# First and last block of a graph-transformer stack: where the 8-bit mask is made, when loads are queued, when the scores are spread

**Trace summary.** How to read it: one execution, slowest core, us unless ns; L and a number is a source line. 1 busy time by engine, 2 the same in 40 slices (tenths; PEclk the granted TensorE clock), 3 DMA queues, 4 the chain that set the end, 5 groups by cost and what they waited for, 6 DMA issues and landing times. The chain is left out here.

```text
span 2185.2 us, 40030 instructions
## 1 busy us (share of the span) xinstructions
PE 1950.9 (89%) x11697; PEld 1733.9 (79%) x11697; DVE 1844.3 (84%) x6399; ACT 1408.8 (64%) x2696; POOL 219.4 (10%) x184
## 2 busy tenths in 40 slices
PE   6999799999999899999999988998999777877774
PEld 5888698888888888888888777877888666766663
DVE  4777788888888988888888899999998767789997
ACT  3777566667766566766666665665665566666675
POOL 1111100000000000000000011111111010000000
PEclk8998799999999999999999999999999899989997
DMA  5566411110112211111111221121121255533332
GB/s 171 196 212 216 157 54 64 60 62 37 60 63 78 90 64 46 51 62 62 63 68 51 92 77 67 62 80 62 62 82 61 87 200 204 207 119 135 125 125 77
DMA packets 103033, 213.78 MB, mean 98 GB/s; under 512 B 7906, under 2 KB 65296, under 8 KB 102928
## 3 DMA queue, kind: packets, MB, share of 16 engines
q1 hardware_dynamic: 102928, 212.52, 26.6%
HBM read 52.06 MB, written 16.78 MB: 32 GB/s over the span
## 5 line engine op out<-in xcount | busy, mean ns | idle before, releaser
L545 ACT ACTIVATE act<-bank,vec 128x512 f32<-128x512 f32 x384 | 265.4, 691 | 385.6 <-PE bank L1125 290.6
L1138 PE MATMUL bank<-w_hi,act_hi 128*128 128x256 f32 x1536 | 452.5, 295 | 14.4 <-DVE act_lo L966 14.4
L1141 PE MATMUL bank<-w_hi,act_lo 128*128 128x256 f32 x1536 | 433.4, 282 | 0.0
L1140 PE MATMUL bank<-w_lo,act_hi 128*128 128x256 f32 x1536 | 432.6, 282 | 0.0
L502 POOL TENSOR_TENSOR rstd<-var_eps,neg_half 128x4 f32<-128x4 f32 x160 | 199.8, 1249 | 1865.8 <-DVE var_eps L739 1865.8
L1123 PE MATMUL bank<-h_hi,w_hi 128*128 128x512 f32 x768 | 320.1, 417 | 49.4 <-DVE y L943 39.1
L966 DVE TENSOR_TENSOR act_lo<-act,act_hi 128x512 fp32r<-128x512 f32 x384 | 256.3, 689 | 63.6 <-ACT act_hi L546 63.1
L1138 PEld LDWEIGHTS bank<-w_hi,act_hi 128*128 128x128 f32 x1536 | 290.0, 189 | 23.7 <-DVE act_lo L966 18.0
L1124 PE MATMUL bank<-h_lo,w_hi 128*128 128x512 f32 x768 | 308.0, 401 | 0.0
L1125 PE MATMUL bank<-h_hi,w_lo 128*128 128x512 f32 x768 | 307.9, 401 | 0.0
L1140 PEld LDWEIGHTS bank<-w_lo,act_hi 128*128 128x128 f32 x1536 | 290.1, 189 | 5.6
(11 more groups left out here) (92 smaller groups left out, 3354.3 us busy)
## 6 DMA issues: line engine op xcount, KB each, us to landing
x_front<-state SPq DMA_DIRECT2D x80, 512.0 KB, 3.3
x_mix<-state SPq DMA_DIRECT2D x80, 512.0 KB, 2.9
state<-y SPq DMA_DIRECT2D x64, 512.0 KB, 2.9
act<-in_adj_dram SPq DMA_DIRECT2D x32, 512.0 KB, 4.9
x_front<-in_x_dram SPq DMA_DIRECT2D x16, 512.0 KB, 4.9
x_mix<-in_x_dram SPq DMA_DIRECT2D x16, 512.0 KB, 5.6
x_outer<-y SPq DMA_DIRECT2D x16, 512.0 KB, 4.3
adj_mask<-edges SPq DMA_DIRECT2D x64, 128.0 KB, 2.3
```

The costliest lines, as they stand in the source:

```text
L545: act_e.activation(act[:, ft % 2, :], HID[ft % 4][:, :], ACT.Gelu, bias=vec[:, c:c + 1])
L1138: pe.matmul(o, act_hi[:, ft % 4, col], w2_hi[:, ft, :], start=(ft == 0 and t % 2 == 0), stop=False, skip_group_check=True)
L1140: pe.matmul(o, act_hi[:, ft % 4, col], w2_lo[:, ft, :], start=False, stop=False, skip_group_check=True)
L1141: last = pe.matmul(o, act_lo[:, ft % 4, col], w2_hi[:, ft, :], start=False, stop=(ft == FT - 1), skip_group_check=True)
```

**Timings so far.**

| | before |
|---|---|
| median of 3 runs | 2184.95 us |
| profiled execution: its time, its span | 2188.1 us, 2185.2 us |
| TensorE, VectorE, ScalarE, GpSimd busy | 1950.9, 1844.3, 1408.8, 219.4 us |
| mean granted TensorE clock of the core | 0.953 |
| block 0, stretch 100 to 200 us: TensorE busy, VectorE busy, granted clock | 94.13, 79.26 us, 0.90 |
| block 5, stretch 2000 to 2140 us: TensorE busy, VectorE busy, granted clock | 110.76, 128.48 us, 0.91 |
| block 4, stretch 1850 to 1880 us: TensorE busy, VectorE busy, granted clock | 22.50, 22.24 us, 1.00 |
| one unit in block 0, in block 4, in block 5, from the timeline | 12.9, 10.5, 16.9 us |
| the eight attention transposes of a unit in block 0, two units of the timeline | 1.91, 1.88 us |

**Reference program.**

```python
x = _layernorm(x + _L0_gnn_ref(x, adj, w, a1, a2))      # block 0: projection, attention, ELU
x = _layernorm(x + _L1_gnn_ref(x, adj, ...))            # blocks 1, 2, 3: attention, layernorm, 256-1024-256 GELU, layernorm
x = _layernorm(x + _L2_gnn_ref(x, adj, ...))            # block 4: attention without projection
x = _layernorm(x + _L3_gnn_ref(x, adj, W, a))           # block 5: projection, attention kept to the top 16, ELU

def _L0_gnn_ref(features, graph, w, a1, a2):
    hidden = jnp.einsum('bni,io->bno', features, w)
    e = leaky_relu(hidden @ a1 + jnp.swapaxes(hidden @ a2, 1, 2), negative_slope=0.1)
    attn = softmax(jnp.where(graph == 0, -1e9, e), axis=-1)
    return elu(jnp.einsum('bij,bjo->bio', attn, hidden))

def _L1_gnn_ref(...), _L2_gnn_ref(...):
    mask = adj + eye(n) > 0        # these blocks add self-loops to the adjacency
...
def _L3_gnn_ref(h, adj, W, a):     # block 5: the plain adjacency again
    e = jnp.where(adj > 0, leaky_relu(e_src[:, :, None] + e_dst[:, None, :], 0.2), -9e15)
    attention = softmax(e, axis=2)
    kth = jax.lax.top_k(attention, 16)[0][:, :, -1:]
    return elu(jnp.einsum('bij,bjo->bio', jnp.where(attention < kth, 0.0, attention), Wh))
```

**Patch.** In block 0 the mask of unit `k+3` is made by VectorE at the end of step `k` (`make_mask`), after the statistics of the residual, and no longer inside `scores`. SyncE writes each raw mask (without self-loops) to a DRAM tensor `raw`; block 5 loads its int8 mask from there (128 KB) and no longer loads the int32 adjacency (512 KB) nor makes the mask on VectorE. In block 0 the adjacency load comes first in the SyncE queue of a step and the stores of the result come last. In the branch of TensorE's step for blocks 0 and 4 (`cur` no FFN block, `mid` not block 5) `turn_attn` comes ahead of `spread_target`.

```diff
@@ -42,6 +42,7 @@
     x_t = x.rearrange("b (i p) d -> p (b i) d", p=P)
     adj_t = adj.rearrange("b (i p) j -> p (b i) j", p=P)
     out_t = out.rearrange("b (i p) d -> p (b i) d", p=P)
+    raw = nc.dram_tensor("raw_mask", (P, PAIRS * T, N), I8, kind="Internal").ap()
     x_outer = nc.dram_tensor("x_outer", (P, PAIRS * T, D), F32, kind="Internal").ap()
 
     ctx = ExitStack()
@@ -150,6 +151,7 @@
         mask_made = sem("mask_made")
         loops_made = sem("loops_made")
         edges_saved = sem("edges_saved")
+        raw_saved = sem("raw_saved")
         y_saved = sem("y_saved")
         y2_saved = sem("y2_saved")
         outer_saved = sem("outer_saved")
@@ -328,18 +330,16 @@
                     sp.sem_inc(taken, 1)
                 if b == 1 and isinstance(g, int):
                     sp.wait_ge(loops_made, min(g, PAIRS))
-                sp.wait_ge(edges_saved, 16 * (g - b * PAIRS + 1))
+                    sp.wait_ge(raw_saved, 16 * min(g, PAIRS))
+                sp.wait_ge(raw_saved if b == TOPK else edges_saved, 16 * (g - b * PAIRS + 1))
                 sp.sem_inc(taken, 1)
-                sp.dma_start(adj_mask[:, :, :], edges[:, rows(g - b * PAIRS), :]).then_inc(mask_in, 16)
-
-            def load_adj(g, b):
-                a = proj_unit(g, b)
-                if known(a):
-                    sp.wait_ge(mask_made, a)
-                if b == TOPK and isinstance(g, int):
-                    sp.wait_ge(act_split, FT * 3 * PAIRS)
-                sp.sem_inc(taken, 1)
-                sp.dma_start(adj_in, adj_t[:, rows(g - b * PAIRS), :]).then_inc(adj_loaded, 16)
+                sp.dma_start(adj_mask[:, :, :], (raw if b == TOPK else edges)[:, rows(g - b * PAIRS), :]).then_inc(mask_in, 16)
+
+            def load_adj(g):
+                if known(g):
+                    sp.wait_ge(mask_made, g)
+                    sp.sem_inc(taken, 1)
+                sp.dma_start(adj_in, adj_t[:, rows(g), :]).then_inc(adj_loaded, 16)
 
             def load_x(g, b, dst, done):
 
@@ -390,8 +390,8 @@
 
             def load_edges(g, near):
                 b = block_of(g, near)
-                if b in PROJ:
-                    load_adj(g, b)
+                if b == 0:
+                    load_adj(g)
                 elif b is not None:
                     load_mask(g, b)
 
@@ -425,16 +425,24 @@
                     sp.dma_start(w_proj[:, :, :], w3.rearrange("(t p) n -> p t n", p=P)).then_inc(wproj_in, 16)
                     sp.dma_start(a_rows[:, :, :], a3.rearrange("(h n) o -> o h n", h=2).to_broadcast([P, 2, D]))\
                       .then_inc(wproj_in, 16)
-                if finished_late(k - 1, prev):
+                if prev in (4, 5) and finished_late(k - 1, prev):
                     store(k - 1, prev, 1 - par)
+                if front == 0:
+                    if block_of(k + 3, front) == 0:
+                        load_adj(k + 3)
+                    sp.wait_ge(mask_made, k + 3)
+                    sp.sem_inc(taken, 1)
+                    sp.dma_start(raw[:, rows(k + 2), :], adj_mask[:, :, :]).then_inc(raw_saved, 16)
                 if cur not in FFN and mid not in FFN:
                     load_front(k + 4, front)
-                if cur not in FFN and front not in FFN and front is not None:
+                if cur not in FFN and (front in (4, 5) or k_is(k, PAIRS - 3)):
                     load_edges(k + 3, front)
                 if front == 0:
                     sp.wait_ge(loops_made, k + 3)
                     sp.sem_inc(taken, 1)
                     sp.dma_start(edges[:, rows(k + 2), :], loop_mask[:, :, :]).then_inc(edges_saved, 16)
+                if prev == 0 and finished_late(k - 1, prev):
+                    store(k - 1, prev, 1 - par)
                 if cur not in FFN and mid is not None:
                     if cur in PROJ:
                         sp.wait_ge(elu_sum, proj_unit(k, cur) + 1)
@@ -779,6 +787,15 @@
                     dve.wait_ge(saved_in, 16 * (n + 1))
                     dve.tensor_tensor(y2[:, :, :], y2[:, :, :], x_saved[:, :, :], ALU.add).then_inc(outer_added, 1)
 
+            def make_mask(g):
+
+                dve.wait_ge(adj_loaded, 16 * (g + 1))
+                if known(g):
+                    dve.wait_ge(max_ready, g)
+                    dve.wait_ge(loops_made, g)
+                    dve.wait_ge(raw_saved, 16 * g)
+                dve.tensor_scalar(adj_mask[:, :, :], adj_in, 1.0, -1.0, ALU.is_lt, ALU.mult).then_inc(mask_made, 1)
+
             def take_scores(g, b, s_bank):
 
                 dve.wait_ge(s_scored, s_unit(g, b) + 1)
@@ -791,21 +808,13 @@
 
             def scores(g, mid, d_bank):
 
-                if mid in PROJ:
-                    a = proj_unit(g, mid)
-                    dve.wait_ge(adj_loaded, 16 * (a + 1))
-                    if known(g):
-                        dve.wait_ge(max_ready, g)
-                    if mid == 0 and known(g):
-                        dve.wait_ge(loops_made, g)
-                    dve.tensor_scalar(adj_mask[:, :, :], adj_in, 1.0, -1.0, ALU.is_lt, ALU.mult).then_inc(mask_made, 1)
                 if by_rows(g, mid):
                     dve.wait_ge(s_summed, g + 1 - ROW_FIRST)
                     dve.wait_ge(bias_ready, g)
                     dve.tensor_scalar(s_col[:, :], s_sum[:, :], score_b[:, mid:mid + 1], None, ALU.add)\
                         .then_inc(s_ready, 1)
-                if mid in PROJ:
-                    dve.wait_ge(mask_made, proj_unit(g, mid) + 1)
+                if mid == 0:
+                    dve.wait_ge(mask_made, g + 1)
                 else:
                     dve.wait_ge(mask_in, 16 * (g - PAIRS + 1))
                 dve.wait_ge(scored, g + 1)
@@ -967,6 +976,8 @@
                                   ALU.subtract).then_inc(act_split, 1)
 
             def step(k, par, prev, cur, mid, front):
+                if k_is(k, -2):
+                    make_mask(0)
                 if k_is(k, AVG0 - 2) or k_is(k, LAST - 2):
                     prepare(k // PAIRS + 1)
                 if cur is not None and cur not in FFN:
@@ -1017,12 +1028,6 @@
                     late_shift(k - 1)
                 if cur not in FFN and front is not None:
                     take_scores(k + 2, front, s_bank)
-                if mid == TOPK:
-                    keep_top(k + 1)
-                if mid not in FFN and front is not None and cur not in FFN:
-                    scores(k + 2, front, d_bank)
-                if prev == 0 and finished_late(k - 1, prev):
-                    finish(0, k - 1, y[:, 1 - par, :, :])
                 if k_is(k, 0):
                     dve.wait_ge(vec_mm, 1)
                     dve.tensor_copy(vec[:, :], TR[0][:, 0:V_ROWS]).then_inc(vec_ready, 1)
@@ -1030,6 +1035,12 @@
                     dve.tensor_scalar(minus_b2[:, :], vec[:, V_B2:V_B2 + LAYERS * KT], -1.0, None, ALU.mult)\
                         .then_inc(vec_ready, 1)
                     prepare(1)
+                if mid == TOPK:
+                    keep_top(k + 1)
+                if mid not in FFN and front is not None and cur not in FFN:
+                    scores(k + 2, front, d_bank)
+                if prev == 0 and finished_late(k - 1, prev):
+                    finish(0, k - 1, y[:, 1 - par, :, :])
                 if cur in PROJ:
                     elu_first(k, cur)
                 if cur is not None and cur not in FFN:
@@ -1058,6 +1069,8 @@
                         next_quarter(cur - 1, 3)
                     if prev in FFN:
                         scale_shift_x(f1, prev - 1)
+                if block_of(k + 3, cur) == 0:
+                    make_mask(k + 3)
                 if mid in FFN:
                     residual(k + 1, 1 - par, cur, mid)
                     moments_of_y(k + 1, 1 - par)
@@ -1290,7 +1303,6 @@
                         turn_x(0, 0)
                     if front is not None:
                         source_target(k, g2, cur, front, s_bank)
-                        spread_target(k, g2, cur, front, d_bank)
                     if k_is(k, 0):
 
                         pe.wait_ge(consts_in, 16 * CONSTS)
@@ -1299,6 +1311,7 @@
                         pe.wait_ge(vec_ready, 1)
                     if mid == TOPK:
                         if front is not None:
+                            spread_target(k, g2, cur, front, d_bank)
                             project(k, g2, front)
                         turn_x(k + 3, front, k)
                         if not (isinstance(k, int) and k + 3 >= UNITS):
@@ -1307,6 +1320,8 @@
                     else:
                         if mid is not None:
                             turn_attn(g)
+                        if front is not None:
+                            spread_target(k, g2, cur, front, d_bank)
                         if front in PROJ:
                             project(k, g2, front)
                         if mid not in FFN:
```

**Effect.** The edit cost 1.0% of the run time.

The changed kernel takes 2209.24 us (median of 4 runs, 2202.99 to 2214.26), the kernel before in the same comparison 2187.14 us: a ratio of 1.0101, 95% interval 1.0064 to 1.0138. It is 1% slower.

A forecast was written before the change was run, and what follows sets the result against it. VectorE was taken to set the pace in block 5, a loop of TensorE and VectorE in block 4, VectorE's loop in block 0. -14 + 8.5 - 3 = -8.5 us gave 2176 us, range 2165 to 2187 us.

The forecast's parts named there:

- -14 in block 5: Block 5, VectorE's chain: conversion and the wait behind it go, 1.00 us in each of about 14 units, 14 us less.
- +8.5 in block 4: Block 4's loop: transposes run first, so the spread comes 0.65 us later in about 13 units, 8.5 us more.
- -3 in block 0: Block 0: waits for adjacency and target sums shrink, conversion and transposes delay VectorE; net 0.2 us less, 16 units, 3 us.
- the later spread: Block 4: transposes hold TensorE about 0.9 us, 0.25 us already a wait; spread 0.65 us later, nothing downstream absorbs it.
- the sum over VectorE's loop: Block 0: by VectorE's loop a unit goes from 12.9 us to between 12.4 and 13.2 us; 0.2 us less taken.
- the way to the other side: Blocks 0 and 4: +8 us and +13.5 us against -14 us give 2192 us; slower by over 0.3% had chance 0.13.

**Why the prediction was wrong.**

The prediction said 2176 us (8.5 us less, as -14 in block 5, +8.5 in block 4, -3 in block 0), with 2165 to 2187 us as its range; measured were 2209.24 us. In the words used here, the spread is TensorE's transposes of the broadcast target scores, which VectorE's masked maximum needs; the mix is TensorE's product of the attention weights with the values.

**The main cause: in block 4 TensorE's attention transposes now stand between the target sums and their spread, on the loop that sets the pace.** With the old order put back in block 4 alone, the kernel took 2194.02 us; with it back in blocks 0 and 4, 2185.41 us, level with the kernel before (ratio 0.9999, 0.9989 to 1.0008). The new order alone, put into the kernel before, made it slower by a ratio of 1.0082 (1.0058 to 1.0105), about as much as the whole change (1.0101).

**The steps that failed, by size.** The forecast was 8.5 us less; the span of the profiled execution grew by 16.6 us, 25.1 us away. Of these, 8.5 us lie in block 0 (3 us less forecast, 5.5 us more measured), 8.3 us in the start, which had no term, 4.5 us in block 4 (8.5 and 13.0 us) and 3.8 us in block 5 (14 us and 10.2 us less). The median lies 22.1 us over the kernel before and so another 5.5 us further off; the clock in block 4 is the likely place of these, as told below.

**Block 4: the mechanism was right and the term was too small.** The prediction counted the later spread, 0.65 us a unit, 8.5 us in all, and took it that TensorE's clock stays. A unit at full clock went from 10.5 to 11.2 us, which is that 0.65 us. But TensorE's idle time ahead of each mix grew from 1.5 to between 2.5 and 2.8 us, and behind it the granted clock fell in part of the units: a mix took 5.38 us for 3.72 us and a unit 12.6 us. The profiled execution lost 13.0 us in block 4 (granted clock 0.94 for 0.97 over the twelve units). Three other traces with the same order there had 0.81 to 0.86 and 12.6 to 12.9 us a unit, where 12 units cost 12 x (12.6 - 10.9) = 20 us or more. In the three traces with the old order put back it was 0.97 again. So the order brings the lower clock. That it does so by the longer idle time is argued from the traces and was not tested by itself: one unit of the kernel before had a mix of 5.41 us behind an idle time of 1.47 us. The four executions of the changed kernel fit this: the two at 2202.99 and 2205.04 us had a mean clock of 0.948 and 0.950 over the launch, the two at 2213.44 and 2214.26 us one of 0.942; but only the one at 2205.04 us was profiled, so where the others lost their time is not shown. The Trainium skill ("TensorE: Matmul & The Clock Gate", section "HAM oscillation — how this bites in real kernels") describes a kernel in which waits between groups of matmuls bring the half rate back again and again; the traces agree in kind, with 0.81 to 0.94 over block 4.

**Block 0: the step that failed is the sum over VectorE's loop, which left out what the early mask releases.** The prediction had 12.4 to 13.2 us a unit for 12.9 and took 0.2 us less. Over 14 units the trace has 13.19 us before and 13.59 us after (+5.5 us). The loop was named rightly (conversion, weights, transposes, spread, masked maximum), but it had no term for GpSimd: the early mask lets GpSimd make its copy with self-loops beside VectorE's attention weights, and of four weight rows of a unit one mostly took 1.27 us for 0.42 us. With that copy kept beside the masked maximum, and the order as changed, the weights were at 418 ns each for 570 ns and a unit took 12.91 us. That is 0.28 us less than before, 3.9 us over 14 units, about the 3 us that were forecast. With the old order but GpSimd left where the change puts it, the weights were at 473 ns and a unit took 12.71 us; with both undone (and the wait at the start too), 12.58 us. So the two costs feed each other: the order costs 0.88 us a unit with GpSimd as changed and 0.33 us with its copy kept back. With the new order alone in the kernel before, conversion and copy in their old places, a unit took 12.87 us. So moving the conversion onto the loop cost nothing net: what it adds there is about made up by what goes with it, probably the wait for the adjacency, which was 1.1 us a unit in that run. How much of the gain the early mask gives and how much the new order of the queue was not separated.

**The start was left out of the sum.** It cost 8.3 us by unit 1, and 6.5 to 6.9 us in three other traces in which the mask of unit 2 stood in the same place. VectorE waited 14.41 us, where it had waited 8.12 us for the weights before, for the store of a raw mask, which had to leave the shared buffer before the mask of unit 2 could be written and was issued, and moved, behind the layer weights. The splits of those weights (about 8 us of VectorE) waited behind it in program order. With that mask made after the splits, unit 1 was reached 6.9 us sooner, and the kernel took 2202.90 us. The medians differ by 6.3 us, which is not clear of their spread, and the trace of that run had a lower clock in block 4 (0.86 for 0.94).

**Block 5: the mechanism was right, the size a little high.** Expected was 14 x 1.00 us; measured was 0.69 us a unit (16.51 to 15.82 us), 9.0 us from unit 82 on and 1.2 us in the three units before. The 0.69 us conversion is the gain; of the 0.31 us wait behind it, most came back as 0.17 us ahead of the masked maximum and small gaps elsewhere. The new order had no part in it: alone in the kernel before, it left the unit at 16.51 us.

Put together, the range was too narrow on the slow side, and the way to the other side that the prediction named (2192 us, for 0.5 us more a unit in block 0 and 0.9 us in block 4) came near in size in both blocks, but put block 0's loss down to conversion and transposes and not to GpSimd's copy, and counted neither the lower clock behind the new order nor the wait at the start.

What stays open: what decides whether an execution runs block 4 at 0.94 or at 0.86, and how often it does. The code of that stage was the same in these traces.

**What to carry to other kernels.**

Before work is swapped on one engine, ask in every stage that shares the code which of the two products the slowest loop waits for: `turn_attn` ahead of `spread_target` was harmless in block 0 as long as GpSimd's copy stayed away from VectorE's weights (12.87 and 12.91 us a unit for 13.19), and cost block 4 13 us or more. A delay on a loop in which TensorE already idles is to be looked at twice, once as itself and once for the clock: here the delay of 0.65 us a unit came to 1.09 to 2 us. And when a producer is moved earlier, look at who it releases (here GpSimd, beside VectorE's weights) and at what must have left its buffer (here a 128 KB store behind 2 MB of weights).

**What the runs showed of the hardware.**

- A VectorE operation of two SBUF inputs (128x256, float32) took 1.27 us instead of 0.42 us when GpSimd's copy of 1.08 us started 0.09 us ahead of it. In the splits at the start a cast with one SBUF input (128x1024, float32) took 1.55 us for 0.69 us beside such a copy, which took 1.80 us itself. The masked maximum, whose inputs are a PSUM bank and one SBUF tile, kept its 0.42 us beside the same copy. The Trainium skill ("GPSIMD Engine Reference", section "8. Key points") says that GpSimd shares its SBUF interfaces with VectorE and contends with instructions of two SBUF inputs; the trace agrees, with about 0.85 us lost for one copy of 1.08 us.
- TensorE's granted clock over the twelve units of block 4 was 0.97 in the four traces with idle times of mostly 1.3 to 1.9 us ahead of the mixes, and 0.94, 0.86, 0.86 and 0.81 in the four with 2.0 to 3.2 us. Between two traces of the same code of that stage at 0.94 and 0.86, a unit differed by 0.6 us.
- A 128 KB store to DRAM that stood behind the layer weights landed 8.3 us after its issue; the next one, behind one 512 KB load, landed in 3.9 us.
